# Quantised blocks: a norm chain for each tile, 7.5 subtracted in the rank product, codes converted on ScalarE

### What does this kernel compute?

```python
def _dequant(q, scale):                      # q: codes 0..15, one scale for each 16 inputs
    w = q.astype(jnp.float32) / 7.5 - 1.0
    return w * jnp.repeat(scale, GROUP, axis=1)

def _qlora_linear(x, q, scale, bias, la, lb):
    w = _dequant(q, scale)
    base = jnp.einsum('btd,od->bto', x, w) + bias
    lora = jnp.einsum('btr,or->bto', jnp.einsum('btd,rd->btr', x, la), lb)
    return base + lora

h = x
for blk in range(3):
    i0, i1 = (2 * blk, 2 * blk + 1)
    y = _qlora_linear(h, qweights[i0], scales[i0], biases[i0], lora_a[i0], lora_b[i0])
    y = _layernorm(y, ln_gamma[blk], ln_beta[blk])
    y = jax.nn.gelu(y, approximate=False)
    y = _qlora_linear(y, qweights[i1], scales[i1], biases[i1], lora_a[i1], lora_b[i1])
    h = y + h
return h                                     # the kernel adds the stage's input x behind it
```

### What does the change do?

Each tile gets its own chain for the norm, in another form (the inverse root directly, without reciprocals). The conversion of codes no longer subtracts 7.5; a second half of the rank factors does, with minus ones for each group of 16 against the scales, so the rank product is 64 deep. In the loop ScalarE converts the codes, and layer 1's are converted and scaled there. The order on ScalarE, VectorE and TensorE changes with it.

```diff
-    HALF_ROOT = float(0x1FBD1DF5 + (1 << 22))
+    ROOT_BITS = float(0x5F3759DF - (1 << 22) - (1 << 30))
...
-        ranks = [ranks0, m.sb("ranks1", [2 * RANK, 2, D])]
+        ranks = [ranks0, m.sb("ranks1", [4 * RANK, 2, D])]
...
-        def from_codes(pool, l):
-            pool.wait_ge(coded[l % 2], 16 * (KT + 1) * (l // 2 + 1))
-            pool.tensor_scalar(w[l % 2], code[l % 2][:, :, :], 1.0, -7.5, ALU.mult, ALU.add).then_inc(w_coded, 1)
-            pool.wait_ge(w_coded, l)
-            for k in range(KT):
-                pool.tensor_tensor(w[l % 2][:, k, :], w[l % 2][:, k, :], scale[l % 2][:, k, :], ALU.mult).then_inc(w_scaled, 1)
-
         def early_pool(pool):
+            for at in (RANK, 3 * RANK):
+                group = ident[at:at + RANK, at:at + RANK].unsqueeze(2).to_broadcast([RANK, RANK, D // RANK])
+                for r in ranks:
+                    pool.tensor_scalar(r[at:at + RANK, 0, :].rearrange("p (g i) -> p g i", g=RANK), group,
+                                       -1.0, None, ALU.mult).then_inc(groups_ready, 1)
+            pool.wait_ge(groups_ready, 4)
...
-            from_codes(pool, 1)
...
         def _(pool):
+            def scaled(l):
+                pool.wait_ge(coded[l % 2], 16 * (KT + 1) * (l // 2 + 1))
+                pool.wait_ge(w_coded, l)
+                for k in range(KT):
+                    pool.tensor_tensor(w[l % 2][:, k, :], w[l % 2][:, k, :], scale[l % 2][:, k, :], ALU.mult).then_inc(w_scaled, 1)
...
-            for l in range(LAYERS - 1):
-                low(l + 1)
-                if l + 2 < LAYERS:
-                    from_codes(pool, l + 2)
+            for l in range(1, LAYERS):
+                scaled(l)
+                low(l)
...
         def _(act):
+            def from_codes(l):
+                act.wait_ge(coded[l % 2], 16 * (KT + 1) * (l // 2 + 1))
+                act.activation(w[l % 2], code[l % 2][:, :, :], ACT.Copy).then_inc(w_coded, 1)
...
             def normalise(l, t):
-                if t % 2 == 0:
-                    act.wait_ge(shift_ready, l + t // 2 + 1)
+                act.wait_ge(shift_ready, NT * (l // 2) + t + 1)
...
             high(0, 1, 2, 3)
+            from_codes(1)
             for l in range(0, LAYERS, 2):
                 if l:
+                    high(l + 1, 0, 1)
                     turned_high(l - 1, 2)
-                high(l + 1, 0, 1)
+                    high(l + 1, 2)
+                normalise(l, 0)
                 if l:
                     turned_high(l - 1, 3)
-                    high(l + 1, 2, 3)
-                normalise(l, 0)
+                    high(l + 1, 3)
+                else:
+                    high(l + 1, 0, 1)
                 normalise(l, 1)
                 if l == 0:
                     high(l + 1, 2, 3)
                 gelu(l, 0)
+                normalise(l, 2)
                 gelu(l, 1)
-                normalise(l, 2)
                 normalise(l, 3)
                 if l + 2 < LAYERS:
+                    from_codes(l + 2)
+                    gelu(l, 2)
                     high(l + 2, 0, 1)
-                gelu(l, 2)
-                if l + 2 < LAYERS:
+                    gelu(l, 3)
                     high(l + 2, 2, 3)
-                gelu(l, 3)
-                if l + 2 < LAYERS:
                     turned_high(l + 1, 0)
                     turned_high(l + 1, 1)
+                    from_codes(l + 3)
...
-            def scale_and_shift(l, i):
-                at = slice(2 * i, 2 * i + 2)
-                for t in (2 * i, 2 * i + 1):
-                    dve.wait_ge(stats_ready, NT * (l // 2) + t + 1)
-                    dve.bn_aggr(mv[:, t, :], stats[:, t, :]).then_inc(mv_ready, 1)
-                dve.wait_ge(mv_ready, NT * (l // 2) + 2 * i + 2)
-                root_step(dve.tensor_scalar(half[:, at], mv[:, at, 1], 56.25 * EPS, 0.5, ALU.add, ALU.mult))
-                root_step(dve.tensor_scalar(root[:, at].bitcast(I32), half[:, at].bitcast(I32), 0.5, HALF_ROOT, ALU.mult, ALU.add))
+            def scale_and_shift(l, t):
+                n = NT * (l // 2) + t + 1
+                half_t, part_t, y = half[:, t:t + 1], part[:, t:t + 1], rstd[:, t:t + 1]
+                dve.wait_ge(stats_ready, n)
+                dve.bn_aggr(mv[:, t, :], stats[:, t, :]).then_inc(mv_ready, 1)
+                dve.wait_ge(mv_ready, n)
+                root_step(dve.tensor_scalar(half_t, mv[:, t, 1:2], 56.25 * EPS, -0.5, ALU.add, ALU.mult))
+                if l:
+                    dve.wait_ge(z_ready, n - NT)
+                root_step(dve.tensor_scalar(y.bitcast(I32), half_t.bitcast(I32), -0.5, ROOT_BITS, ALU.mult, ALU.add))
                 for _ in range(STEPS):
-                    root_step(dve.reciprocal(part[:, at], root[:, at]))
-                    root_step(dve.tensor_tensor(part[:, at], part[:, at], half[:, at], ALU.mult))
-                    root_step(dve.scalar_tensor_tensor(out=root[:, at], in0=root[:, at], scalar=0.5, in1=part[:, at],
-                                                       op0=ALU.mult, op1=ALU.add))
-                if l:
-                    dve.wait_ge(z_ready, NT * (l // 2 - 1) + 2 * i + 2)
-                root_step(dve.reciprocal(rstd[:, at], root[:, at]))
-                dve.scalar_tensor_tensor(out=shift[:, at], in0=mv[:, at, 0], scalar=-1.0, in1=rstd[:, at],
-                                         op0=ALU.mult, op1=ALU.mult).then_inc(shift_ready, 1)
+                    root_step(dve.tensor_scalar(part_t, half_t, y, y, ALU.mult, ALU.mult))
+                    root_step(dve.tensor_scalar(y, part_t, 1.5, y, ALU.add, ALU.mult))
+                dve.tensor_scalar(shift[:, t:t + 1], mv[:, t, 0:1], -1.0, y, ALU.mult, ALU.mult).then_inc(shift_ready, 1)
...
                 if l:
                     add(l - 1, 3)
+                    add_rank(l + 1, 0)
                     turned_low(l - 1, 1)
-                    add_rank(l + 1, 0, 1)
+                    add_rank(l + 1, 1)
+                    statistics(l, 0)
+                    add_rank(l + 1, 2)
                     turned_low(l - 1, 2)
...
-                    pe.wait_ge(ranked[l % 2], 64 * (l // 2 + 1))
+                    pe.wait_ge(ranked[l % 2], 96 * (l // 2 + 1))
+                    pe.wait_ge(groups_ready, 4)
...
-                    r = slice(RANK * (k % 2), RANK * (k % 2) + RANK)
+                    r = slice(2 * RANK * (k % 2), 2 * RANK * (k % 2) + 2 * RANK)
...
-                    elif t == 0 and l < LAYERS - 1:
+                    elif l and t == 0 and l % 2 == 0:
                         rank_product(l + 1, 2, 3)
                     if NT * l + t >= 2 and NT * l + t - 2 < NT * (LAYERS - 1):
                         turn(*divmod(NT * l + t - 2, NT))
+                    if l % 2 and t == 1 and l < LAYERS - 1:
+                        rank_product(l + 1, 2, 3)
...
     for i in range(2):
-        sp.dma_start(ranks[RANK * i:RANK * i + RANK, 0, :], la[l]).then_inc(ranked, 16)
-        sp.dma_start(ranks[RANK * i:RANK * i + RANK, 1, :], lb[l]).then_inc(ranked, 16)
+        sp.dma_start(ranks[2 * RANK * i:2 * RANK * i + RANK, 0, :], la[l]).then_inc(ranked, 16)
+        sp.dma_start(ranks[2 * RANK * i:2 * RANK * i + RANK, 1, :], lb[l]).then_inc(ranked, 16)
+        sp.dma_start(ranks[2 * RANK * i + RANK:2 * RANK * i + 2 * RANK, 1, :], scales[l]).then_inc(ranked, 16)
```

More of the change, by code:

```diff
@@ L2000, in quantized_blocks @@
         zT_hi, zT_lo = m.sb("zT_hi", [P, KT, TOK], F32R), m.sb("zT_lo", [P, KT, TOK], F32R)
-        stats, half, part = m.sb("stats", [P, NT, 6]), m.sb("half", [P, NT]), m.sb("part", [P, NT])
+        stats = m.sb("stats", [P, NT, 6])
         rstd, shift = m.sb("rstd", [P, NT]), m.sb("shift", [P, NT])
@@ L2005, in quantized_blocks @@
         pick_ready, picks_ready = m.sem("pick_ready"), m.sem("picks_ready")
-        w_coded, rank_done, w_summed, w_hi_ready, w_ready = (m.sem(n) for n in (
-            "w_coded", "rank_done", "w_summed", "w_hi_ready", "w_ready"))
+        groups_ready, w_coded, rank_done, w_summed, w_hi_ready, w_ready = (m.sem(n) for n in (
+            "groups_ready", "w_coded", "rank_done", "w_summed", "w_hi_ready", "w_ready"))
         y_done, stats_ready, mv_ready, roots, shift_ready, z_ready = (m.sem(n) for n in (
@@ L2044, in quantized_blocks @@
         mv = small[:, 0:2 * NT].rearrange("p (t i) -> p t i", i=2)
-        root = small[:, 2 * NT:3 * NT]
+        half, part = small[:, 2 * NT:3 * NT], small[:, 3 * NT:4 * NT]
         block = ctx.enter_context(nc.Block())
@@ L2200, in _ @@
                     add(l - 1, 3)
+                    add_rank(l + 1, 0)
                     turned_low(l - 1, 1)
-                    add_rank(l + 1, 0, 1)
[L2203 to L2208, removed]
-                    add_rank(l + 1, 0, 1)
-                statistics(l, 1)
-                scale_and_shift(l, 0)
+                    add_rank(l + 1, 1)
+                    statistics(l, 0)
+                    add_rank(l + 1, 2)
```

(27 more changed lines are left out.)

### What does the profiler show before the change?

The page is one execution under the profiler, slowest core; times in us unless marked ns, Lnnn a source line. Parts: engine busy times, 40 slices in busy tenths (PEclk is TensorE's granted clock), DMA queues, the critical chain, the costliest instruction groups (busy, mean ns, idle before and its releaser), DMA issues. The chain is left out here.

```text
span 1768.5 us, 31296 instructions
## 1 busy us (share of the span) xinstructions
PE 1591.7 (90%) x13061; PEld 1248.8 (71%) x13061; DVE 948.3 (54%) x1708; ACT 663.2 (38%) x1001; POOL 296.4 (17%) x221
## 2 busy tenths in 40 slices
PE   6997868999369999999999999999997999994887
PEld 3455646888357878878787888878875787773565
DVE  3234565888325546455564546555466835424554
ACT  2223333777222434434253334435344222221443
POOL 0003113355210000000000000000003423314452
PEclk9998989999779999999999999999997999997899
DMA  9965034998440211203021221204003222122330
GB/s 356 366 209 187 13 146 171 348 358 335 161 112 1 75 39 52 62 20 95 1 76 39 63 52 38 76 20 99 2 5 128 84 96 73 61 87 69 107 107 24
DMA packets 91593, 195.04 MB, mean 110 GB/s; under 512 B 11303, under 2 KB 46759, under 8 KB 83134
## 3 DMA queue, kind: packets, MB, share of 16 engines
q1 hardware_dynamic: 87838, 181.84, 31.6%
q0 software_dynamic: 3040, 10.15, 1.5%
q10 hardware_dynamic: 576, 1.05, 0.2%
HBM read 181.82 MB, written 11.20 MB: 109 GB/s over the span
## 5 line engine op out<-in xcount | busy, mean ns | idle before, releaser
L1814 PE MATMUL cross_ps_r<-cross_T_hi,kv_wk_hi 128*128 128x400 f32 (+1 forms) x512 | 185.1, 361 | 15.2 <-ACT cross_keys L1610 9.7
L1701 DVE CUSTOM_DVE_ANT_0 cross_pr<-cross_ps_s,cross_mask 128x400 f32<-128x400 f32 (+2 forms) x256 | 134.5, 571 | 87.1 <-PE cross_ps_s L1834 86.6
L1814 PE MATMUL cross_ps_r<-cross_T_lo,kv_wk_hi 128*128 128x400 f32 (+1 forms) x512 | 178.4, 348 | 0.0
L1814 PE MATMUL cross_ps_r<-cross_T_hi,kv_wk_lo 128*128 128x400 f32 (+1 forms) x512 | 178.0, 348 | 0.0
L1823 PE MATMUL cross_ps_r<-kv_wv_hi,cross_T_hi 128*128 128x512 f32 (+1 forms) x416 | 170.1, 409 | 0.0
L1823 PE MATMUL cross_ps_r<-kv_wv_lo,cross_T_hi 128*128 128x512 f32 (+1 forms) x416 | 163.9, 394 | 0.0
L1823 PE MATMUL cross_ps_r<-kv_wv_hi,cross_T_lo 128*128 128x512 f32 (+1 forms) x416 | 163.8, 394 | 0.0
L1610 ACT ACTIVATE cross_keys<-cross_ps_r,cross_bk 128x400 f32<-128x400 f32 (+1 forms) x128 | 76.0, 595 | 226.5 <-PE cross_ps_r L1814 226.5
L1629 ACT ACTIVATE cross_pT<-cross_ps_r 128x512 f32<-128x512 f32 (+1 forms) x184 | 88.4, 514 | 161.4 <-PE cross_ps_r L1846 160.8
L1691 DVE TENSOR_TENSOR cross_vals<-cross_ps_r,cross_bv 128x512 f32<-128x512 f32 (+1 forms) x104 | 71.7, 689 | 144.0 <-PE cross_ps_r L1823 141.2
L1592 POOL TENSOR_SCALAR cross_mask<-cross_mask 128x1601 f32<-128x1601 int32 x8 | 16.2, 2024 | 713.4 <-DMA cross_mask<-in_mask 713.4
(11 more groups left out here) (350 smaller groups left out, 3193.6 us busy)
## 6 DMA issues: line engine op xcount, KB each, us to landing
moe_raw<-in_w SPq DMA_DIRECT2D x48, 1024.0 KB, 7.3
ctx_raw_T<-in_ctxT SPq DMA_DIRECT2D x24, 1024.0 KB, 14.2
kv_raw_T<-in_ctxT SPq DMA_DIRECT2D x48, 400.0 KB, 4.4
ctx_rows_first<-in_ctxN SPq DMA_DIRECT2D x8, 1024.0 KB, 10.2
att_raw_v<-in_a_wv SPq DMA_DIRECT2D x8, 1024.0 KB
att_raw_o<-in_a_wo SPq DMA_DIRECT2D x16, 512.0 KB, 4.4
kv_raw_T<-in_ctxT SPq DMA_DIRECT2D x16, 402.0 KB, 7.1
cross_mask<-in_mask SPq DMA_DIRECT2D x16, 400.2 KB, 4.8
```

The lines of the kernel that those rows point to most:

```text
L1701: dve.tensor_tensor_reduce(pr[:, h, cols], ps_s[:, h, 0:CHV[c]], neg[:, cols], 1.0, LOW, ALU.add, ALU.max, cmax[:, h, c:c + 1]).then_inc(m ...
L1814: mm = pe.matmul(ps_r[:, at, 0:CHW[c]], w, t, start=(k == 0 and n == 0), stop=(k == KT - 1 and n == 2))
```

### How fast was the old version?

| What | Value |
|---|---|
| time, median of 3 runs | 1770.89 us (1768.27 to 1771.68) |
| the profiled execution's own time | 1770.2 us |
| its span | 1768.5 us |
| busy share: TensorE, VectorE, ScalarE, GpSimd | 90%, 54%, 38%, 17% |
| loop of the quantised blocks, 1639.10 to the end | 129.4 us |
| TensorE busy, granted clock, 1650 to 1667 | 16.12 of 17.00 us, 1.00 |
| the same, 1689 to 1711 | 16.33 of 22.00 us, 0.84 |
| the same, 1733 to 1768.5 | 25.69 of 35.50 us, 0.90 |

### Faster or slower?

The edit saved 1.1% of the run time.

The changed kernel took 1751.24 us (median of 4 runs, 1750.83 to 1752.85) against 1771.29 us (4 runs, 1768.27 to 1773.31): a ratio of 0.9892, 95% interval 0.9876 to 0.9908, 20.05 us less. The profiled execution took 1751.02 us, its span is 1749.3 us.

The account below looks back on a forecast made before the run. The prediction took TensorE to be held in the last stage by its late entry and by waits for the norm. 13.3 + 8.5 + 1 - 2 = 20.8 us off 1770.9 gave 1750 us, range 1743 to 1759.

Parts of the forecast that it names:

- the entry: Way into the last stage: without GpSimd's layer 1 weights ahead of the barrier, the stage starts 13.3 us earlier.
- the norm: Last stage: own chains, starting one tile earlier, remove some 8.5 of TensorE's 10.4 us of waits for normalised tiles.
- what goes against it: Last stage: longer VectorE chains and ScalarE's conversions may delay rank sums and low parts, 2 us in all.
- A chain takes 1.8 us: VectorE's norm in the last stage: nine steps at 0.2 us spacing take about 1.8 us, against 2.57 for a pair.
- the forecast's case for a slower kernel: ScalarE's conversions wait for late codes, gelu behind them: 6 us in each of five layers, 1780 us; slower 0.03.
- Granted clock gives 1 us: Last stage: fewer gaps may spare TensorE some of the granted clock lost there, 1 us.

### Why was the prediction right, and two of its terms were not?

The forecast was 1750 us (1743 to 1759), and 1751.24 us was measured. The sum, 20.8 us for a measured 20.05, is right partly by luck, because two wrong terms cancel. In the two traces the entry gave 13.0 us, the waits for normalised tiles 10.2 and TensorE's shorter busy time 1.7; waits for rank sums took 1.2 back, waits for low parts 2.2 and other idle time 0.6, which leaves 20.9. So the norm was forecast 1.7 us too small, and what goes against it 2.0 too small.

The main cause is in two halves. The first is the entry: GpSimd no longer makes layer 1's weights ahead of the barrier, and the way from the layernorm's first statistics to the loop's first matmul went from 23.2 to 10.2 us. With that move alone the kernel took 1761.2 us against 1770.3. The second is VectorE's chain for the norm, which holds back the normalised tile that TensorE transposes: TensorE's wait for it went from 10.4 to 0.2 us, and the loop from 129.4 to 121.5. A large part of that is a blocked instruction: seven of the eighteen products in the old chain waited for a GpSimd instruction to end. In the kernel before, exchanging the places of two small tiles, product in PSUM and root in SBUF, was by itself worth 9.3 us (1760.4 against 1769.6).

Point by point:

- *The entry gives 13.3 us.* It gave 13.0, by the mechanism named: VectorE is last at the barrier, with the added loads and fills still ahead of it. Not foreseen: with the move alone the loop grew by 1.7 us, 1.5 of them waits of TensorE, since GpSimd's conversion and scaling then run beside VectorE's low parts of layer 0 (3.47 us for two instead of 1.47). In the changed kernel this does not show: ScalarE converts layer 1's codes there, and the two low parts take 1.48 us.
- *The norm takes 8.5 of the 10.4 us of waits away.* It took 10.2, but the mechanism given, the wait for the second tile, is only one part. The prediction took one chain of 2.57 us for all. Counted with the aggregates, three took 2.9 us and three 3.7, 5.1 and 5.8, because the product of two columns in SBUF waited for GpSimd (up to 1.53 us instead of 0.16). A chain for each tile in the old form made the loop 127.0 us; with the product in PSUM 123.2; the new form, 121.5. The wait for the second tile has its share too: with pairs put back in the changed kernel, whose chains of 2.9 us were hardly blocked, TensorE waited 8.3 us for normalised tiles and the kernel took 1756.2 us.
- *A chain takes 1.8 us.* It takes 2.34: a step with per-partition scalars from tiles lasts 0.22 to 0.29 us, so spacing is 0.26 and not 0.20. What that cost was not run by itself, but it lies on a path that TensorE waits for: in layer 4 ScalarE waited 3.44 us for the shift of tile 1 with the gelu of tile 0 behind it, and TensorE 2.3 us for the low part that follows. With chains 0.2 us longer (the old form, product in PSUM) that longest wait was 2.5 us, and with pairs put back all waits for low parts were 0.7 us and not 3.5.
- *ScalarE's conversions and the longer work of VectorE cost 2 us, through layers 3 and 5.* This is the step that failed, in size and place. With the conversions back on GpSimd the kernel took 1746.8 us, 4.4 less than the changed one (the intervals of the two ratios overlap, but the loop too was 4.3 us shorter), and TensorE's wait for rank sums went from 5.1 to 0.7 us. Layers 3 and 5 account for 1.1 us of it (two waits of 0.56), layers 2 and 4 for 3.4 (two of 1.7), where the conversion of 1.9 us stands ahead of gelu. That is the path of the forecast's case for a slower kernel, gelu behind a conversion; what it lacked here were late codes. The waits for low parts, 2.2 us more than before the change, stayed at 3.5 us without ScalarE's conversions; with pairs put back they were 0.7, so they came with the chain for each tile and the order that goes with it.
- *Granted clock gives 1 us.* TensorE's busy time in the loop fell by 1.7 us, with the mean granted clock at 0.96 and not 0.90.

Two things stay open. One is how much the chain for each tile was needed. The move of layer 1's weights alone gave 9.2 us and the exchange of places alone 9.3, and their sum, 18.5 us, is near the 20.05 of the whole change; the two together, with pairs and GpSimd's conversions kept, were not run. The other is what the 7.5 in the rank product is worth alone, which was not run either. The matmul of the rank product took a median of 0.63 to 0.66 us 64 rows deep against 0.64 to 0.69 with 32, so the matmul itself did not get slower.

### What carries over to other kernels?

A barrier ends with its last engine: look which one arrives last, and move work that nothing needs for 20 us behind it. In a chain of short steps look at the longest instance of each step and not at the median or at one clean chain: a product of two columns with median 163 ns and maximum 1529 ns cost about 9 us of the kernel, and putting one of its inputs in PSUM took that away. Moving work to an engine with low busy share is not free: what counts is what stands behind it in that engine's order, here gelu, and it cost 4.4 us at 38% busy.

### What did the runs show of the hardware?

- A VectorE product of two SBUF inputs of two columns each, 0.16 us alone, lasted 0.94, 1.53 and 0.91 us beside GpSimd and ended within 0.03 us of the end of a GpSimd instruction; with one input in PSUM it lasted 0.167 to 0.169 us in all 18 cases. So two columns are no protection from such a wait.
- The same shows on larger instructions with two SBUF inputs: two low parts took 3.47 instead of 1.47 us, and six rows of bias 1.65 instead of 0.68, beside GpSimd's conversion and scaling; the four multiplications of the scaling took 6.21 instead of 4.92 us.
- The granted clock was lower around such a wait. In the kernel before TensorE idled 5.67 us ahead of 1702.91, and the mean clock of 1689 to 1709 was 0.83, a mix of its levels of 1.2 and 2.4 GHz; with the product in PSUM no wait for a tile was over 2.8 us and the same stretch had 1.00, though the clock also fell there once, after a wait of 2.74 us (0.92 over 1729.00 to 1758.70). In these two executions 5.7 us less in VectorE's chains went with 9.7 us less of loop.
